# Chunked linear attention on one core: full-array products gathered in two runs per step, and the sums over former chunks moved one step later

## What was changed

TensorE's step is put in a new order with two places for full-array products: the turn of k, then v and q of the next group; later the turn of x, the output projection and k of the next group. `inter` of all three chunks of a group becomes one run in the following step, behind that group's `intra`; the state buffers go from three to six to hold until then, and the input ring from six to nine. The division by the sums, the turn, the projection and all that follows move with it, so output statistics and the residual of a group stand one step later. The turned sums and the decay sums change places in PSUM (`oT_ps` to the scores banks, `cum_ps` beside v). No product is dropped or added, and sizes stay.

```diff
-H_RING = 2 * GROUPS
+H_RING = 3 * GROUPS
+S_RING = 2 * TILES
-        S = ring("S", [P, 2, SB])
+        S = [sb(f"S{i}", [P, 2, SB]) for i in range(S_RING)]
-        cum_ps = bankS[:, 1, HB * C:HB * C + TILES * H]
+        cum_ps = bankV[:, TILES * VD:TILES * VD + TILES * H]
-        oT_ps = bankVS[:, 0:2, HB * C:HB * C + TILES * C]
+        oT_ps = bankS[:, :, HB * C:HB * C + TILES * C]
-        STEPS = range(-2, N_GROUPS)
+        STEPS = range(N_GROUPS)
...
+            def inter(g):
+                r = g % GROUPS
+                pe.wait_ge(s_nd, TILES * (g + 1))
+                for j in range(TILES):
+                    T = TILES * g + j
+                    if T % CHUNKS == 0:
+                        continue
+                    pe.wait_ge(s_S, state_copies(T))
+                    for half in (0, 1):
+                        x0 = P * j + C * half
+                        for hh in (0, 1):
+                            ch = slice(C * hh, C * hh + C)
+                            mm = pe.matmul(nd_ps[rows_of(half, hh), half, SB * j:SB * j + SB], q[r][ch, x0:x0 + C],
+                                           S[T % S_RING][ch, half, :], start=False, stop=True, skip_group_check=True)
                 mm.then_inc(s_inter, 1)
...
             for c in STEPS:
-                if cur:
-                    open_sums(c)
-                    add_state(c, 0)
-                    inter(c, 0)
-                if new:
-                    make_q(n)
-                    make_v(n)
-                if cur:
-                    scores(c, 1)
-                    intra(c, 0)
-                    add_state(c, 1)
-                    inter(c, 1)
-                    scores(c, 2)
-                    intra(c, 1)
-                if new:
-                    make_k(n)
...
-                if cur:
-                    add_state(c, 2)
-                    inter(c, 2)
-                if old:
-                    turn(m)
-                if new:
-                    cumulate(n)
-                if cur:
-                    intra(c, 2)
-                if new:
-                    turn_k(n)
...
-                if old:
-                    project(m)
...
-                if ahead:
-                    turn_x(a)
-                if new and c >= 0:
-                    scores(n, 0)
+                n, m, a, e = c + 1, c - 1, c + 2, c - 2
+                if c > 0:
+                    turn_k(c)
                 if new:
+                    make_v(n)
+                    make_q(n)
+                if c > 0:
+                    scores(c, 0)
+                add_state(c, 0)
+                if 0 <= m:
+                    inter(m)
+                add_state(c, 1)
+                scores(c, 1)
+                if ahead:
+                    turn_x(a)
...
+                if 0 <= e:
+                    project(e, o_ps)
+                if new:
+                    make_k(n)
+                scores(c, 2)
+                open_sums(c)
+                add_state(c, 2)
+                intra(c, 0)
+                if new:
+                    cumulate(n)
+                intra(c, 1)
+                if 0 <= m:
+                    turn(m)
+                intra(c, 2)
+            inter(LAST)
+            project(NEXT_LAST, o_ps)
             turn(LAST)
-            project(LAST)
+            project(LAST, o_last)
```

More of the change, by code:

```diff
@@ L262, in _, with spread_q @@
             load_text(2)
-            for c in STEPS:
[L265 to L281, removed]
+            def spread_q(n):
+                sp.wait_ge(s_q, n + 1)
+                if n >= GROUPS:
+                    sp.wait_ge(s_sc, TILES * (n - 2))
+                else:
+                    sp.wait_ge(s_zero, 1)
+                x0 = P if n == 0 else 0
+                for h4 in range(HB):
+                    sp.dma_start(qbd[n % GROUPS][h4::HB, h4, x0:],
+                                 q[n % GROUPS][h4::HB, x0:]).then_inc(s_qbd[n % GROUPS], 16)
+            spread_q(0)
+            load_text(3)
+            load_image(3)
+            for c in STEPS:
+                n, t = c + 1, c + 4
+                if t < N_GROUPS:
+                    if t >= H_RING:
+                        sp.wait_ge(s_h2, t - H_RING + 1)
+                    load_text(t)
+                    if t % GROUPS == 0:
+                        load_image(t)
+                if n < N_GROUPS:
+                    spread_q(n)
                 if 0 <= c - 4:
                     store(c - 4)
-            for g in (N_GROUPS - 4, N_GROUPS - 3):
+            for g in range(N_GROUPS - 4, NEXT_LAST):
                 store(g)
@@ L466, in turn_x @@
                 pe.wait_ge(s_ln, 3 * g + 3)
-                if g > 0:
-                    pe.wait_ge(s_kt, g)
+                if g == 1:
+                    pe.wait_ge(s_kt, 1)
+                elif g > 1:
+                    pe.wait_ge(s_q, g)
                 for j in range(TILES):
@@ L497, in cumulate @@
                 pe.wait_ge(s_before, 3 * g + 3)
-                if g == 0:
-                    pe.wait_ge(s_u, 1)
+                if g == 1:
+                    pe.wait_ge(s_himg, 3)
+                elif g < GROUPS:
+                    pe.wait_ge(s_vc, g + 1)
                 else:
-                    pe.wait_ge(s_A, TILES * g)
+                    pe.wait_ge(s_oc, g - 2)
                 for half in (0, 1):
@@ L594, in relu_scores, with square @@
                 act.activation(A[j][:, :, :, :].rearrange("p b h l -> p b (h l)"), sc_ps, ACT.Relu).then_inc(s_A, 1)
-            def square(g, src):
-                for j in range(TILES):
-                    ins = act.activation(sq[j][:, :], src[:, j, :], ACT.Square, accum_out=ss[g % GROUPS][:, j:j + 1])
-                ins.then_inc(s_osq, 1)
-            for c in STEPS:
-                n, m, a, e = c + 1, c - 1, c + 2, c - 2
-                new, cur, old, ahead = 0 <= n < N_GROUPS, 0 <= c < N_GROUPS, 0 <= m < N_GROUPS, a < N_GROUPS
-                r, mr, ar, er_ = n % GROUPS, m % GROUPS, a % GROUPS, e % GROUPS
+            def square(g, src, tiles):
+                for j in tiles:
+                    ins = act.activation(sq[j][:, :], src[:, j, :], ACT.Square, accum_out=ss[g % GROUPS][:, j:j + 1])
+                return ins
@@ new lines, in copy_turned, with decay_k, copy_ktok @@
+            def copy_turned(g):
+                act.wait_ge(s_oTps, g + 1)
+                act.activation(oT[g % GROUPS][:, :].rearrange("p (j b l) -> p b j l", j=TILES, b=2),
+                               oT_ps.rearrange("p b (j l) -> p b j l", j=TILES), ACT.Copy).then_inc(s_oT, 1)
+            def decay_k(g):
+                act.wait_ge(s_clip, g + 1)
+                act.activation(vp[g % GROUPS][:, :, :, E], cc[g % GROUPS][:, :, :], ACT.Exp, scale=-1.0).then_inc(s_dk, 1)
+            def copy_ktok(g):
+                act.wait_ge(s_ktps, g + 1)
+                act.activation(ktok[g % GROUPS][:, :, :], xqk_ps.rearrange("p (t n) -> p t n", t=TILES),
+                               ACT.Copy).then_inc(s_kt, 1)
@@ new lines, in exp_q, with exp_k, read_v @@
+            def exp_q(g):
+                act.wait_ge(s_qps, g + 1)
+                act.activation(eq[g % GROUPS][:, :], xqk_ps, ACT.Exp, bias=minus_one[:, 0:1]).then_inc(s_qe, 1)
+            def exp_k(g):
+                act.wait_ge(s_kps, g + 1)
+                act.activation(ek[g % GROUPS][:, :], xqk_ps, ACT.Exp, bias=minus_one[:, 0:1]).then_inc(s_ke, 1)
+            def read_v(g):
+                act.wait_ge(s_vps, g + 1)
+                act.activation(ez[g % GROUPS][:, :, :], v_ps[:, :, D:VD], ACT.Exp, scale=-1.0).then_inc(s_ez, 1)
+                act.activation(vs[g % GROUPS][:, :, :], v_ps[:, :, 0:D], ACT.Copy).then_inc(s_vc, 1)
@@ new lines, in log_decay, with copy_x, copy_projected @@
+            def log_decay(g):
+                act.wait_ge(s_lam, 2 * g + 2)
+                act.activation(L[g % GROUPS][:, :, :], er[g % GROUPS][:, :, :], ACT.Ln, scale=0.1,
+                               bias=base[:, 0:1]).then_inc(s_L, 1)
+            def copy_x(g):
+                act.wait_ge(s_xTps, g + 1)
+                act.activation(xT[g % GROUPS][:, :], xqk_ps, ACT.Copy, bias=1.0).then_inc(s_xT, 1)
+            def copy_projected(g):
+                act.wait_ge(s_ops, g + 1)
+                act.activation(oc[g % GROUPS][:, :, :], o_ps, ACT.Copy).then_inc(s_oc, 1)
@@ new lines, in normalise_out @@
+            def normalise_out(g):
+                r = g % GROUPS
+                act.wait_ge(s_rn2, 3 * g + 3)
+                act.wait_ge(s_out[r], 32 * (g // GROUPS))
+                for j in range(TILES):
+                    ins = act.activation(y[r][:, j, :], h2[r][:, j, :], ACT.Identity, scale=sc2[r][:, j:j + 1],
+                                         bias=rn2[r][:, 1, j:j + 1])
+                ins.then_inc(s_y, 1)
+            exp_q(0)
+            read_v(0)
+            log_decay(0)
@@ new lines, in _ @@
+            exp_k(0)
+            decay_k(0)
+            copy_ktok(0)
```

(196 more changed lines are left out.)

205 lines of the change are left out of this document (61 added, 144 removed).

## What the kernel has to compute

```python
x = layernorm(h)
q, k, v = split(x @ qkv_w.T + qkv_b)              # 8 heads of 16
q = (elu(q) + 1) / sqrt(16);  k = elu(k) + 1
lam = 0.9 + 0.1 * sigmoid(x @ decay_w.T + decay_b)
cum = clip(cumsum(log(lam), axis=tokens), -50, 50)
kd, qd = k * exp(-cum), q * exp(cum)
state = cumsum(kd (x) v, axis=tokens);  ksum = cumsum(kd, axis=tokens)
out = (qd . state) / (qd . ksum + 1e-6)
out = out @ out_w.T + out_b
h = h + out * rsqrt(mean(out * out) + 1e-8) * norm_scale
h = h + layernorm(h)
```

## Where the time went without the edit

| what | value |
|---|---|
| time, median of 3 runs | 263.56 us (262.54 to 264.69) |
| profiled execution, its own time | 263.23 us |
| its span, mean granted TensorE clock | 261.4 us, 0.981 |
| TensorE matmul busy | 238.5 us (91%) |
| TensorE weight load busy | 185.3 us (71%) |
| VectorE busy | 189.5 us (72%) |
| GpSimd busy | 168.3 us (64%) |
| ScalarE busy | 165.8 us (63%) |
| chain that ended last | PE 88%, DVE 3%, POOL 3%, DMA 2% |

### Profiler output for the unedited kernel

How to read it: one execution, slowest core, us unless ns; L and a number is a source line. 1 busy time by engine, 2 the same in 40 slices (tenths; PEclk the granted TensorE clock), 3 DMA queues, 4 the chain that set the end, 5 groups by cost and what they waited for, 6 DMA issues and landing times.

```text
span 261.4 us, 13782 instructions
## 1 busy us (share of the span) xinstructions
PE 238.5 (91%) x5750; PEld 185.3 (71%) x5750; DVE 189.5 (72%) x847; ACT 165.8 (63%) x469; POOL 168.3 (64%) x317
## 2 busy tenths in 40 slices
PE   4798989999989999999999999999999999999710
PEld 1545768778767787878878787877878878787610
DVE  2568656677777797688769778877877977777581
ACT  2334636776766776677677767767766776776531
POOL 7034303429749668877976787796687679765654
PEclk9999999999999999999999999999999999999975
DMA  5900112011122223122212312321231232013022
GB/s 149 268 11 29 42 46 64 13 55 51 48 63 63 66 70 90 52 62 78 78 53 64 90 54 53 85 80 43 70 90 38 79 80 64 33 36 94 4 59 64
DMA packets 26307, 17.20 MB, mean 66 GB/s; under 512 B 3459, under 2 KB 25603, under 8 KB 26245
## 3 DMA queue, kind: packets, MB, share of 16 engines
q1 hardware_dynamic: 25828, 16.12, 21.7%
q10 hardware_dynamic: 416, 0.20, 0.3%
HBM read 6.47 MB, written 4.72 MB: 43 GB/s over the span
## 4 chain that ended last, share of the span: by engine, by line
PE 88%; DVE 3%; POOL 3%; DMA 2%; issue 1%; SPq 1%; ACT 1%; POOLq 0%; DVEq 0%; ACTq 0%
PE bankVS L355 14%; PE bankN L412 12%; PE bankX L493 8%; PE bankX L489 8%; PE bankVS L481 6%; PE bankN L396 6%; PE bankVS L461 6%; PE bankST L432 5%; PE bankX L515 5%; PE bankVS L449 3%; PE bankX L470 3%; PE bankVS L360 3%; DMA wts<-in_weights 2%; PE bankVS L458 1%; PE bankVS L299 1%
## 5 line engine op out<-in xcount | busy, mean ns | idle before, releaser
L594 ACT ACTIVATE A<-bankVS 128x512 f32<-128x512 f32 x72 | 43.0, 597 | 23.6 <-PE bankVS L360 23.6
L927 POOL TENSOR_TENSOR rr<-ms,minus_half 128x3 f32<-128x3 f32 x24 | 21.2, 885 | 50.7 <-DVE ms L783 50.6
L412 PEld LDWEIGHTS bankN<-vp,A 64*64 64x64 f32 x2304 | 45.2, 134 | 5.8 <-issue 1.6
L412 PE MATMUL bankN<-vp,A 64*64 64x17 f32 x2304 | 47.4, 205 | 1.2 <-issue 1.2
L355 PE MATMUL bankVS<-qbd,k 64*64 64x256 f32 x576 | 47.5, 397 | 0.2 <-ACT A L594 0.2
L954 POOL TENSOR_TENSOR rn<-ve,minus_half 128x3 f32<-128x3 f32 x24 | 20.5, 853 | 26.1 <-DVE ve L737 26.1
L943 POOL TENSOR_SCALAR y<-h,sc,rn 128x128 f32<-128x128 f32 x65 | 34.1, 535 | 2.3
L959 POOL TENSOR_SCALAR xn<-h,rn 128x128 f32<-128x128 f32 x72 | 32.5, 464 | 2.5
L748 DVE TENSOR_TENSOR S<-bankST,cst 128x136 f32<-128x136 f32 x64 | 19.0, 297 | 20.2 <-PE bankST L432 20.0
L727 DVE BATCH_NORM_STATS2 stat<-h 128x6 f32<-128x128 f32 x144 | 32.2, 279 | 0.1
L481 PEld LDWEIGHTS bankVS<-wf,xT 128*128 128x128 f32 x144 | 20.2, 190 | 6.4
(11 more groups left out here) (127 smaller groups left out, 525.5 us busy)
## 6 DMA issues: line engine op xcount, KB each, us to landing
qbd<-q SPq DMA_DIRECT2D x92, 48.0 KB, 1.9
result<-y SPq DMA_DIRECT2D x46, 96.0 KB, 2.5
h<-in_txt SPq DMA_DIRECT2D x32, 96.0 KB, 2.8
h<-in_txt SPq DMA_DIRECT2D x16, 64.0 KB, 2.4
pix<-in_patches SPq DMA_DIRECT2D x1, 512.0 KB, 6.7
h<-himg SPq DMA_DIRECT2D x7, 64.0 KB, 2.0
pix<-in_patches SPq DMA_DIRECT2D x1, 384.0 KB, 5.1
wts<-in_weights SPq DMA_DIRECT2D x1, 324.0 KB, 4.2
```

The source lines that it names most:

```text
L412: mm = pe.matmul(nd_ps[rows_of(half, hh), half, c0:c0 + W1E], A[j][tok, hh, h4, :], vp[r][tok, j, HB * hh + h4, :], start=False, stop=(h4 ...
L594: act.activation(A[j][:, :, :, :].rearrange("p b h l -> p b (h l)"), sc_ps, ACT.Relu).then_inc(s_A, 1)
```

## A guess before measuring

The prediction took TensorE to bound the kernel where the change acts and summed 263.6 - 7.4 (round trips) - 2.4 (second gain) + 1.2 (new waits) + 1.4 (end) = 256.4 us, with a range of 250.5 to 262.0 us.

## On the chip

Run time went down by 1.3%.

The kernel with the change takes 260.76 us (median of 16 runs, 257.78 to 263.99) against 263.32 us (median of 16) before. The ratio is 0.9871, with a 95% interval of 0.984 to 0.9903: about 1.3%, 3.4 us, faster, where 7.2 us had been forecast. The span of that execution is 259.8 us at a mean granted clock of 0.974.

What follows compares the result with a forecast made beforehand.

Steps and rivals of the forecast that it cites:

- the direction: Whole kernel: faster by over 1% at chance 0.82, within 1% at 0.11, slower by over 1% at 0.07.
- the round trip: TensorE going between quarter and full-array products: about 0.31 us each, three a step becoming two, 7.4 us over 24 steps.
- the 0.36 forecast: Saving per step in us that the forecast's 7.4, 2.4 and 1.2 us over 24 steps add up to.
- The bound: TensorE bounds the kernel where the change acts: busy 59.77 of 60 us in the steady stretch, VectorE 48.22.
- the pairs of the forecast: Chain rows pricing the switches: L489 against L481, about 0.19 us entering full mode; L432 behind full or quarter products, 0.12 more.
- The second gain: Each inter and intra follows its needed copy or relu by a run of other products: 0.1 us a step, 2.4 us.
- The new waits: ScalarE's new order delays the second scores' relu and q's product: about 0.05 us a step, 1.2 us lost.
- The end: One more stage outstanding at the end: the inter run and one more scaling and statistics cost about 1.4 us.
- The forecast's way to the slower side: ScalarE and VectorE hand results late, TensorE waits 0.5 us more each step, about 266 us; slower by over 1%: 0.07.

Runs made afterwards that it cites:

- the late state product and the half relu: Changed kernel with the second state product behind the second scores and each group's first-scores relu handling only half its columns: 263.73 us, ratio 1.0008.

## Looking back

### Why the prediction was wrong: the direction and the round trip were right, the waits were mis-sized

**The main cause.** A step is TensorE's work for one group of three chunks, and there are 24. The change saved 0.18 us a step (8.96 us against 9.14), half of the 0.36 forecast, because it left too little work between the first and the second scores of a step. There stand a state product, the run of sums over former chunks and a second state product, 0.47 to 0.59 us of work in all, of which the sums are 0.24 to 0.35. Over it run a chain through VectorE (first state product, state copy of 0.31 us, second state product) and one through ScalarE (scores, relu of 0.60 us, next scores), and both end at about the same moment. TensorE waits 0.29 us a step. The step's 0.18 us make 4.3 us over 24 steps, the longer end takes 0.8 back, and the measured gain is 3.4 us. With one more group of products (the third chunk's masked sums, 0.44 us) put into that stretch and the second state product behind the second scores, the step fell from 8.96 to 8.77 us and the time to 252.95 us, a ratio of 0.9593 to the kernel before against 0.9871 for the change.

**The bound: right.** TensorE bounds the steady stretch. It is busy 59.12 of 60 us after the change, and 60.00 when the stretch is covered, and the time follows its order of work.

**The round trip, 0.31 us: right in size, partly by luck.** The forecast priced going from quarter products to full ones and back from two pairs of chain rows, and counted one trip fewer a step, 7.4 us. With k's product taken out of its run again, the four groups of products at the added switches grew by 0.28 us a step, 6.7 us over 24. Between the kernels before and after, four such groups shrank by 0.26 us by the starts: the masked sums ahead of k's product from 0.54 to 0.44 us, k's product from 0.84 to 0.77, the turn of x from 0.45 to 0.38, the third state product from 0.17 to 0.15. But the pairs of the forecast did not show where the price lies. Its rows run between modelled ends of products. By the starts, its first full product behind quarter ones takes 0.749 us for 768 columns and the one behind it 0.788 for 816, or 0.742 for 768: no difference. The price lies in the quarter group ahead of the switch and in the last full product. The Trainium skill, in "TensorEngine Tiling (Array Packing)" under "Key Properties", says that changing the tiling mode drains TensorE; by that rule every switch costs something, and this trace agrees, with its 0.28 us for a switch there and back.

**The second gain, 0.1 us a step: right in sign, too small, and for another reason.** Something beyond the round trip was gained. From 9.14 us, minus 0.28 for the trip and plus 0.29 for the new wait, the step would be 9.15; it is 8.96, so about 0.19 us of stalls went away. The forecast put this gain on scores that had followed their relu closely. In the steady stretch before, from 60 to 230 us, the list of waits has none for a relu, and by the starts the sums ahead of the third scores take 0.14 us, 0.02 above the shortest. By the starts, what is long there is the state product between the masked sums and the sums over former chunks that add to the same PSUM bank (timeline of the kernel before, TensorE alone):

```profile
124.51 0.33 PE L432 MATMUL bankST<-vp,ktok 64*64 64x68 f32 x8
124.81 0.35 PE L396 MATMUL bankN<-S,q 64*64 64x68 f32 x8
```

That is 0.30 us in every step, and 0.25 us for the one behind the opening of the sums in two of three, where the first state product of the changed kernel takes 0.12 us: 0.27 us more a step in the mean. In the changed kernel the sums over former chunks no longer follow so closely on the masked sums that they add to. This would explain the 0.19 us; it is read off, and no run took it apart.

**The new waits, 0.05 us a step: the step that failed.** This was the term that was mis-sized: it measured 0.29 us a step, 7 us over 24 steps against the 1.2 set down. The forecast also named the wrong mechanisms, that q's exponential would hold up the relu ahead of the second scores and that the copy of turned k would hold up q's product. In the steady stretch, from 60 to 230 us, no wait for turned k is listed. In the trace the exponential was done at 120.88 and the relu began at 121.01, with the end of its scores. The relu is not late; the work that hides it is short. And the state copy, for which the forecast counted only the sums that read it and not the next state product, set the wait first: the second state product starts 0.04 us behind its end. When only the second state product was moved out of its way, the wait passed to the relu (0.22 to 0.34 us, 22 times) and the step rose to 9.06 us. The forecast's way to the slower side was of this kind, at 0.5 us a step; the truth lay between.

**The end, 1.4 us: right in kind.** From the end of the last product to the end of the span it is 12.3 us, 11.5 before: 0.8 us. With the sizes that the runs showed, and with the second gain as what the step leaves over, the forecast's sum reads 263.6 - 6.7 - 4.6 + 7.0 + 0.8 = 260.1 us.

**What was left out.** The forecast has no term for gaps in TensorE's stream without a releaser. In the profiled executions they total 1.2 us before and 1.8 us after, so they explain little of this result. They weigh more in others: with the second state product alone moved they total 5.7 us, and that kernel takes 269.15 us.

### What to carry to other kernels

Gathering products of one kind to save switches shortens the stretches between producer and consumer of the other kind. For each pair that crosses to another engine and back (scores and relu, state product and copy), add up the work that will stand between, by durations from rows, and hold it against the whole round (here 0.31 + 0.06 us for the copy, 0.60 + 0.06 for the relu, plus the end of the product itself). Where two such rounds span the same stretch, covering one only hands the wait to the other; and a filler that writes what the next product adds to brings a wait of its own, here 0.26 us, and still 0.14 us with an unrelated product of 0.12 us between. Compare steps as well as times: one variant was 3.9 us faster with a step only 0.05 us shorter.

### What the runs showed of the hardware that was not expected

**TensorE can stand still with nothing to wait for.** With the second state product alone moved, the masked sums at the end of a step (the timeline, TensorE alone) stand still in the middle of one group, waiting for nothing that the profile shows:

```profile
134.74 0.42 PE L415 MATMUL bankN<-vp,A 64*64 64x17 f32 x15
136.43 0.42 PE L415 MATMUL bankN<-vp,A 64*64 64x17 f32 x15 [1.26 <-issue]
```

In the six kernels that have such gaps in L415 (L412 before), 27 of them of 0.1 us or more from 42 us on, each ended 1.2 to 1.6 us after a 16 KB packet of the queue for instructions had landed, which points to code that came late. That is read off, not tried. The masked sums are where the code goes fastest, 64 instructions in 0.44 us. Both kernels in which the third chunk's masked sums stand apart from the other two show none. The Trainium skill, in "Runtime: NRT & Kernel Launch" under "Instruction fetch mechanics", says that each engine fetches its code in blocks of 16 KiB while it runs, and that the cost of crossing into the next is mostly hidden. The block size agrees with the packets; if the gaps are its cost, it does not stay hidden here: 0.1 to 1.5 us at a time.

**The granted clock can fall behind such a gap.** In the changed kernel it was 1.00 (2.4 GHz) until TensorE had stood still for most of 1.5 us, then 0.50 (1.2 GHz) for 3.4 us though the engine was busy again (windows):

```profile
230.00:234.50 4.50, 4.50 (x167) 3.50 (x159) 3.50 (x13) 3.07 (x11) 1.28 (x2) 1.00 0.23 69
234.50:236.00 1.50, 0.37 (x25) 0.27 (x17) 1.43 (x10) 0.53 (x3) 0.88 (x1) 1.00 0.23 50
236.00:239.00 3.00, 2.94 (x44) 2.16 (x48) 0.32 (x2) 1.00 (x2) 1.26 (x3) 0.50 0.07 16
```

It does not always: with the late state product and the half relu, the same stillness left the clock at 1.00 at 146.5 us, though a longer one in the same execution, 1.42 us up to 237.74, was followed by 3.4 us at 0.50.

```profile
145.00:146.50 1.50, 0.23 (x14) 0.17 (x10) 1.45 (x8) 0.51 (x3) 1.32 (x3) 1.00 0.21 53
146.50:149.50 3.00, 2.97 (x43) 2.16 (x46) 0.72 (x4) 1.64 (x4) 2.92 (x7) 1.00 0.17 50
```
